# A two-layer graph network on one core: all row copies issued by GpSimd

### Which function is being tuned?

```python
# layer 0, N = M = 8192, F = 64
scores = (Wh @ a1)[:, None] + (We @ a2)[None, :]
e = where(scores > 0, scores, 0.2 * scores)
e = where(adj > 0, e, NEG_BIG)
h = elu(softmax(e, axis=1) @ entity_embs + item_embs)
x = layernorm(x + h)
# layer 1
a = (adj == 1)
x1 = a @ x / sum(a, axis=1)
x = layernorm(x + concat([x1, x], axis=1) @ weight + bias)
```

### What was edited?

`HEAD` is the number of stretches whose row copies GpSimd issues, on the semaphores `head_ld`. It becomes 18, the number of stretches. The copies of stretch u stay behind the load of the first pair of stretch u + 1 in GpSimd's order; those of the last stretch stand in the loop of the repeated loads, ahead of the sixth. The copies are of one row and at most 16 tiles each, as before.

```diff
-HEAD = 5
+HEAD = 18
@@ gpsimd, loop over the pairs
-                for u in range(HEAD):
+                for u in range(HEAD - 1):
                     if q == first_pair(u + 1) - (u == 0):
                         place_rows(u)
             for r in range(BP):
+                if r == ESLOTS:
+                    place_rows(HEAD - 1)
                 if r < ESLOTS:
                     pool.wait_ge(edge_st[r], stores_of(r))
                 else:
```

### What did one profiled run look like?

The page is one execution under the profiler, slowest core; times in us unless marked ns, Lnnn a source line. Parts: engine busy times, 40 slices in busy tenths (PEclk is TensorE's granted clock), DMA queues, the critical chain, the costliest instruction groups (busy, mean ns, idle before and its releaser), DMA issues.

```text
span 1508.1 us, 42640 instructions
## 1 busy us (share of the span) xinstructions
PE 1379.4 (91%) x18576; PEld 719.0 (48%) x18576; DVE 1057.2 (70%) x1690; ACT 1118.2 (74%) x1086; POOL 337.2 (22%) x582
## 2 busy tenths in 40 slices
PE   6689968989999999999999999999999999998896
PEld 3234323334343443434343433433433449998896
DVE  7867887967897799678977988798784642422322
ACT  0689967979999899989998999999999970000000
POOL 1221442232232223222322222223212200000000
PEclk9799979999999999999999999999999999999998
DMA  7978999999999999999999999999999998997970
GB/s 193 185 130 171 203 188 211 189 192 186 207 175 217 196 196 180 224 183 185 201 201 197 180 217 189 210 176 220 179 175 166 213 217 261 309 321 250 304 246 22
DMA packets 134124, 304.12 MB, mean 202 GB/s; under 512 B 29825, under 2 KB 29889, under 8 KB 133681
## 3 DMA queue, kind: packets, MB, share of 16 engines
q0 software_dynamic: 75904, 216.92, 76.8%
q1 hardware_dynamic: 55729, 80.26, 17.9%
q10 hardware_dynamic: 2304, 4.20, 0.8%
HBM read 386.88 MB, written 66.91 MB: 301 GB/s over the span
## 4 chain that ended last, share of the span: by engine, by line
issue 32%; PE 31%; ACT 21%; DVE 13%; DMA 2%; POOL 1%; SPq 0%; ACTq 0%; DVEq 0%; POOLq 0%
PE ps L1019 19%; ACT prob L826 16%; PE ps L1007 8%; DVE best L557 4%; ACT ps L817 4%; DVE off L542 2%; PE ps L1069 2%; DVE ps L564 1%; PE ps L1025 1%; DMA adjb<-adj_t 1%; PE ps L955 1%; DMA off<-rowst 1%; DVE edge L552 1%; PE ps L990 1%; POOL off L426 1%
## 5 line engine op out<-in xcount | busy, mean ns | idle before, releaser
L826 ACT ACTIVATE prob<-ps,t_lo 125x1024 f32<-125x1024 f32 x528 | 579.4, 1100 | 60.6 <-PE ps L1007 59.4
L1019 PE MATMUL ps<-prob,ent 125*32 125x256 f32 x8448 | 573.9, 390 | 14.7 <-ACT denT L835 14.7
L817 ACT ACTIVATE ps<-s_bc,t_hi 125x1024 f32<-125x1024 f32 x477 | 533.1, 1118 | 14.9
L1019 PEld LDWEIGHTS ps<-prob,ent 125*32 125x32 f32 x8448 | 222.5, 110 | 338.1 <-issue 177.2
L1007 PE MATMUL ps<-off,negrow 128*128 128x512 bf16 x1056 | 324.6, 390 | 52.2 <-DVE ps L564 19.8
L1019 PE MATMUL ps<-prob,ones 125*32 125x256 f32 x4224 | 328.5, 383 | 0.0
L557 DVE TENSOR_TENSOR best<-best,off 125x2048 bf16<-125x2048 bf16 x264 | 321.1, 1216 | 1.1
L542 DVE TENSOR_SCALAR off<-adjb,code 125x1024 bf16<-125x1024 bf16 x528 | 237.6, 491 | 65.7 <-PE ps L1007 46.8
L437 POOL DMA_DIRECT2D edges<-edge x214 | 116.0, 542 | 666.9 <-DVE edge L552 662.8
L1069 PE MATMUL ps<-adjb,off 125*128 125x129 f16 x4224 | 244.8, 221 | 8.6 <-DVE ps L788 8.6
L1069 PEld LDWEIGHTS ps<-adjb,off 125*128 125x128 fp8e4 x4224 | 244.1, 98 | 9.0 <-issue 8.9
(11 more groups left out here) (122 smaller groups left out, 472.2 us busy)
## 6 DMA issues: line engine op xcount, KB each, us to landing
adjb<-adj_t POOLq DMA_DIRECT2D x264, 512.0 KB, 11.2
edges<-edge POOLq DMA_DIRECT2D x231, 256.0 KB, 9.2
off<-edges SPq DMA_DIRECT2D x77, 768.0 KB, 5.1
edge<-adj_t POOLq DMA_DIRECT2D x33, 512.0 KB, 11.0
s_bc<-s_row SPq DMA_DIRECT2D x8, 512.0 KB, 8.4
ent<-ent_t SPq DMA_DIRECT2D x2, 1056.0 KB, 6.8
x_d<-x SPq DMA_DIRECT2D x8, 260.0 KB, 9.3
xs<-x_t SPq DMA_DIRECT2D x8, 256.0 KB, 12.8
```

Of the source, the lines that this page charges most:

```text
L817: A.activation(score[g % 2][0:J], s_bc[0:J, b % 2, :], ACT.Relu, bias=t_hi[0:J, jt:jt + 1]).then_inc(relu_in, 1)
L826: A.activation(prob[0:J, g % PROBS, :], score[g % 2][0:J], ACT.Exp, bias=t_lo[0:J, jt:jt + 1]).then_inc(prob_in, 1)
L1019: ins = M(ps[r * COL:(r + 1) * COL, 4 + k // 2, k % 2 * QUART:(k % 2 + 1) * QUART], side, pr[:, r * QUART:(r + 1) * QUART], start=fresh an ...
```

### How fast was the old version?

| | us |
|---|---|
| median of three runs | 1509.85 |
| the profiled execution's own time | 1509.9 |
| span of its profile | 1508.1 |
| TensorE matmuls busy | 1379.4 |
| ScalarE busy | 1118.2 |
| VectorE busy | 1057.2 |
| GpSimd busy | 337.2 |

### Did it help?

Run time went up by 0.51%.

The kernel with all row copies on GpSimd takes 1516.06 us (median of 15 runs, 1512.45 to 1523.45); the kernel before takes 1510.1 us beside it (15 runs, 1504.83 to 1514.44). The ratio is 1.0051, 95% interval 1.0039 to 1.0062: slower by half a per cent. By the two medians that is 6.0 us, by the ratio 7.7 us (5.9 to 9.4). The profiled execution took 1513.9 us with a span of 1511.9 us.

The account below looks back on a forecast made before the run. The prediction took ScalarE and TensorE to set the pace together where the change acts. It added 9 us for holds on GpSimd to 1510, giving 1519 us, range 1506 to 1545 us.

Parts of the forecast that it names:

- Nothing to win: SyncE's row copies: said to cost next to nothing; 13.2 of 13.6 us of matmul waits fell in the first stretches.
- The hold and its size: GpSimd's queue: waiting for rows and issuing nine copies makes the next adjacency load leave about 7.5 us late.
- How it reaches TensorE: Later stretches: the late load delays VectorE's first relu of the next stretch, costing 0 to 3 us a stretch.
- a close race: Later stretches: late load, sweep and relu take 30 to 33 us; the relu is due after about 30 to 34.
- Thirteen stretches at 0.7 us: Stretches after the fifth: average loss of about 0.7 us each from the hold, 9 us in all.
- The end: End of the first layer: the hold falls between loads VectorE uses well before TensorE needs them; counted as nothing.
- The strongest other way: Everywhere: five prefetch slots swallow the 7.5 us, relus stay in time, end at 1509 us; within 0.5% given 0.43.

### Why was the prediction right in its direction and wrong in its path?

The change makes the kernel 6 us slower (1510.1 to 1516.06 us) for two reasons. The main cause is that GpSimd stands still for about 9 us a stretch, waiting for the rows and issuing nine copies; the adjacency loads behind it leave late and in a bunch, and a store of SyncE's, which shares the full transfer engines with them, lands past the point where VectorE needs it. With a hold alone, a little longer (11 us a stretch), and the copies left on SyncE, the kernel took 1515.68 us against 1508.08; with all copies on GpSimd but issued a few at a time, without a hold, the first layer of the profile took no longer than before (1026.6 us from the fifth stretch's rows, 1027.2 before, 1030.5 with the change). The second is a longer end of the program: 4.8 us against 3.3 between the last store's issue and the end of the span, and 0.2 us outside it, 1.7 us together. That leaves about 4.3 of the 6.0 us for the hold (6.0 if the slowdown is taken by the ratio, 7.7 us); the first layer of the one profile grew by 3.3.

- *Nothing to win.* The prediction said that SyncE's copies cost next to nothing. Right: with the copies on GpSimd TensorE's waits for copied rows did not shrink (13.6 us before, 17.7 after, all but a few tenths in the first stretches, which the change leaves alone).
- *The hold and its size.* It put the next load 7.5 us late. Right: in the stretch at 642 us the gap between two loads grew from 2.6 to 9.8 us, 7.2 us more.
- *How it reaches TensorE.* This step failed. The prediction had the late load delay the first vector relu of the next stretch, "a close race". The race was close, and the relu won it everywhere: in the stretch at 642 us VectorE was ready for it and waited 1.98 us for ScalarE, and TensorE waited for it in none of the later stretches (one wait of 5.5 us, at 311 us, was there before with 5.6). The prediction's own figures lean that way too: at its 4.2 us a pair, 15 to 17 tiles are 31.5 to 35.7 us and not 30 to 34, against 30 to 33 us for the late load. What grew was another relu, once a block, behind the weighing step, which the prediction left out. That step must wait for SyncE's store of the block before, some 21 us after its issue. The store landed in 6.9 to 16.0 us before and in 22.0 to 22.2 us after, so VectorE stood still for about 1.2 us in five of six blocks (in the sixth it waited 1.44 us for a late load), and six relu waits grew by 7.4 us in all. With the store issued first and only that store waited for, the loads stayed as late (14.4 us) but the kernel took 1512.8 us against 1508.08, and five of the six waits were back under 0.9 us; the sixth, behind a late load, stayed at 1.83. How much of the hold's cost goes through the store is not settled by that: by the first layer of its profile 0.4 of the 3.3 us is left, by the medians, its longer end taken off, 3.1 of the 4.3.
- *What makes the store late.* Not the hold alone. With the copies issued without a hold the store still landed in 20.9 to 21.8 us, and VectorE waited 1.4 us for it in all (by the medians that kernel lost 2 us more than its longer end explains); with a hold and no copies it landed in 22.2 to 22.6 us, and VectorE waited 7.9 us. The copies alone bring the store to the edge of its slack and the hold pushes it over. The store's landing also varies without either: with the first layer of the kernel before it took 21 us in two blocks of another profile.
- *The size.* Thirteen stretches at 0.7 us made 9 us. The relus that this term was for cost nothing. What the hold did cost, 4 to 6 us, came at the relu behind the weighing step, mostly through the store, and the end of the program added 1.7; the prediction had no term for either. That its sum came near the measured 6 us is luck. The cost bends sharply with the hold, because the race was won by only some 2 us. With 6 to 7 us more of hold a stretch it was lost, relus in the later stretches waited up to 5.8 us, and the kernel took 1565.11 us.
- *The end.* The prediction counted nothing for the end of the first layer. Right for the copies ahead of the repeated loads: from the last of the six relu waits to the end of the first layer 105.4 us pass before and 105.6 after. It did not think of the end of the program, which took 1.5 us more. That such a growth needs nothing from the first layer is shown by 105 further copies put into the second layer of the kernel before: the same first layer, an end stretch of 8.4 us, 1514.55 us against 1509.25.
- *The strongest other way*, that the prefetch slots swallow the hold, held for TensorE at the relus behind the late loads, though VectorE itself waited 63.8 us for loads instead of 18.0. It failed for the store.

The Trainium skill, page "DMA: Bandwidth & Descriptors", section "Queues, rings and completion order", says that each transfer engine takes the queues that have work in turn, a packet at a time. The traces agree in so far as the store is slowed and not shut out: in the ten microseconds from 670 to 680 us its queue moved 1112 packets before, while the software queue was busy 84.8%, and 159 after, while that was at 104.5%. No run here tests the order itself.

What fills the end stretch stays open. It grew in all six kernels that sent some hundred more row copies through GpSimd's queue and in neither of the two that did not. But kernels with the same 138 copies have 4.8 us where each stretch's copies were issued in one go and 8.0 us where they were spread between the loads; why is not known. The Trainium skill, page "Runtime: NRT & Kernel Launch", section "The ~15µs preamble/postamble breakdown", lists a reset of the DMA rings, some 2 us, behind the kernel; no row here shows whether it is that which grows.

A sum of waits is not a time: the six waits grew by 7.4 us, while the first layer grew by 3.3 us between the two profiles. The granted clock was lower in the profile of before (0.970 against 0.977 over the span), which hides part of it. The 4.3 us rests on the medians and the end stretch, not on the waits. Two profiles of the same first layer differ by 1.5 us, so this split between the two causes is rough.

### What carries over to other kernels?

An in-order queue that issues prefetches should not also wait for something made late: the wait delays the loads behind it, and where the transfer engines are full, as here, the backlog outlives the hold by some 20 us. Look for who else uses those engines with little slack: here it was not the delayed loads but a store on another queue, and its wait sat far from the place of the edit. And when a trace's main phase is back to its old length but the time is not, look at what lies behind the last instruction.

### What did the runs show of the hardware?

The program's end was longer in every kernel that sent more through GpSimd's software queue: 3.3 us from the last store's issue to the end of the span with 30 single-row copies, 4.7 to 8.4 us with 135 to 138, though the store itself lands in 2.0 to 2.1 us each time. The cost of holding an issuing engine is strongly bent: about 9 us a stretch cost 4 to 6 us in all, 11 us cost 7.6, and 15 us some 55 (the end of the program taken off).
